# Three offset buffers, three tent slots, eight-row column chunks, and far taps and statistics moved ahead of the layer's last products

**Profiler page.** One profiled execution on the slowest core, in us unless ns is written; L12 is line 12 of the kernel. 1 busy time (PEld: TensorE's weight loads), 2 busy tenths in 40 slices (PEclk: granted clock), 3 DMA queues, 4 the chain that ended last, 5 costly groups with the idle time before them and its releaser, 6 DMA issues.

```text
span 905.5 us, 30232 instructions
## 1 busy us (share of the span) xinstructions
PE 652.5 (72%) x13944; PEld 452.1 (50%) x13944; DVE 592.2 (65%) x823; ACT 462.5 (51%) x623; POOL 124.3 (14%) x187
## 2 busy tenths in 40 slices
PE   2409999999987486877787388567776876809493
PEld 1104555567854365655565255346655655605252
DVE  6894062211336978888887444798888888577365
ACT  3505424432332767768776141577777668532423
POOL 6000000000033113122210004222122111000000
PEclk9758999999999889898899779979999898958796
DMA  4000000000058866476543008956667555000002
GB/s 155 0 0 2 2 3 3 3 16 4 17 156 264 292 221 205 182 250 206 183 173 127 1 3 200 344 191 226 240 225 233 174 185 205 10 2 3 1 4 94
DMA packets 27754, 108.73 MB, mean 120 GB/s; under 512 B 10100, under 2 KB 14836, under 8 KB 23528
## 3 DMA queue, kind: packets, MB, share of 16 engines
q0 software_dynamic: 13376, 86.80, 28.5%
q1 hardware_dynamic: 14248, 19.97, 6.9%
HBM read 91.84 MB, written 19.65 MB: 123 GB/s over the span
## 4 chain that ended last, share of the span: by engine, by line
DVE 30%; PE 28%; DMA 21%; ACT 8%; issue 7%; POOL 3%; SPq 2%; DVEq 0%; ACTq 0%; POOLq 0%
DMA arena<-offsets_by_batch 17%; PE psum L1222 13%; DVE arena L730 5%; DVE arena L731 5%; PE psum L1198 5%; DVE arena L729 4%; POOL arena L1484 3%; PE psum L1414 3%; DVE arena L416 2%; PE psum L1269 2%; DMA offsets<-arena 2%; ACT arena L1068 2%; SPq L466 1%; PE psum L1235 1%; ACT arena L1067 1%
## 5 line engine op out<-in xcount | busy, mean ns | idle before, releaser
L1302 PE MATMUL psum<-arena 64*64 64x297 f32 (+4 forms) x4512 | 244.1, 367 | 111.0 <-ACT arena L1078 58.3
L1302 PEld LDWEIGHTS psum<-arena 64*64 64x64 f32 x4512 | 186.6, 146 | 167.7 <-issue 102.1
L1056 ACT ACTIVATE arena<-arena 128x2304 f32<-128x2304 f32 (+1 forms) x32 | 71.7, 2242 | 121.3 <-DMA arena<-offsets_by_batch 121.3
L1484 POOL DMA_DIRECT2D arena<-offsets_by_batch x128 | 77.7, 620 | 286.2 <-DVE arena L731 271.7
L1222 PE MATMUL psum<-arena 32*32 32x512 f32 x3456 | 115.1, 597 | 0.3 <-DVE arena L653 0.3
L1269 PE MATMUL psum<-arena 32*32 32x512 f32 x2304 | 83.1, 616 | 21.3 <-issue 15.5
L729 DVE SCALAR_TENSOR_TENSOR arena<-arena 128x792 f32<-128x792 f32 (+3 forms) x96 | 92.4, 963 | 7.8 <-ACT arena L1068 7.4
L1222 PEld LDWEIGHTS psum<-arena 32*32 32x32 f32 x3456 | 73.6, 103 | 39.9 <-issue 13.0
L730 DVE SCALAR_TENSOR_TENSOR arena<-arena 128x792 f32<-128x792 f32 (+3 forms) x96 | 92.2, 960 | 0.0
L731 DVE SCALAR_TENSOR_TENSOR arena<-arena 128x792 f32<-128x792 f32 (+3 forms) x96 | 92.2, 960 | 0.0
L1078 ACT ACTIVATE arena<-psum 128x792 f32<-128x792 f32 (+1 forms) x96 | 82.5, 860 | 9.0 <-PE psum L1307 8.2
(11 more groups left out here) (137 smaller groups left out, 621.1 us busy)
## 6 DMA issues: line engine op xcount, KB each, us to landing
arena<-offsets_by_batch POOLq DMA_DIRECT2D x112, 576.0 KB, 8.1
arena<-offsets_by_batch POOLq DMA_DIRECT2D x16, 624.0 KB, 7.4
offsets<-arena SPq DMA_DIRECT2D x32, 256.0 KB, 10.7
offsets_by_batch<-offsets SPq DMA_DIRECT2D x184, 24.0 KB
columns<-arena POOLq DMA_DIRECT2D x8, 320.0 KB, 6.7
arena<-columns POOLq DMA_DIRECT2D x8, 320.0 KB, 11.3
arena<-in_x SPq DMA_DIRECT2D x4, 512.0 KB, 5.3
out<-arena SPq DMA_DIRECT2D x8, 256.0 KB, 2.2
```

The costliest lines, as they stand in the source:

```text
L1302: ins = t_.matmul(ps_t(s, bank + r, first * K * w, many * K * w), window, ap(g_at(unit, d0) + first * TW + s * w, [[GS + TW, many], [SLOTS ...
L1484: g.dma_start(cols(in_at(n, 0), 2 * in_rows(n) * W, 64 * r + 32 * half, 32), bass.AP(batch_d.tensor, 2 * (4 * r * NB + n) * INS, [[0, QW / ...
```

**Timings so far.**

| what | value |
|---|---|
| median of 3 runs | 912.49 us (911.18 to 913.99) |
| the profiled execution | 907.34 us, its span in the trace 905.5 us |
| busy in the span: PE, DVE, ACT, POOL | 72%, 65%, 51%, 14% |
| granted TensorE clock, mean | 0.898 of full |
| DMA, mean over the span | 120 GB/s |
| share of the chain of waits: transfer of the arranged offsets to the arena | 17% |
| mean of one: ACT L1056, L1067, L1068, L1078 | 2242, 881, 884, 860 ns |
| mean of one: DVE L723, L729, L730, L731 | 1370, 963, 960, 960 ns |

**Computes.**

```python
def deform_conv(x, w, b, ow, ob):
    off = conv2d(x, ow, ob).reshape(Bn, K, 2, Hh, Ww)          # K = 9 taps
    cy = iy + dy + off[:, :, 0]; cx = ix + dx + off[:, :, 1]
    y0 = floor(cy); x0 = floor(cx); wy = cy - y0; wx = cx - x0
    samp = gather(y0, x0, (1-wy)*(1-wx)) + gather(y0, x0+1, (1-wy)*wx) \
         + gather(y0+1, x0, wy*(1-wx)) + gather(y0+1, x0+1, wy*wx)
    return einsum('bckhw,ock->bohw', samp, w) + b

def group_norm1(x, gamma, beta):                               # over c, h, w of an image
    ...
h = relu(group_norm1(deform_conv(x, w1, b1, ow1, ob1), g1, be1)) + x
h = relu(group_norm1(deform_conv(h, w2, b2, ow2, ob2), g2, be2)) + h
```

**Modification.** The offset buffers become three, the ring of tents three slots, and the column buffers hold at most nine rows instead of 17, with eight chunks instead of four. A load of batch `n` waits for the tents of batch `n - 3`. The far taps of a layer are counted, and the statistics of five of its eight chunks are taken, right after the last batch's tents; those of the other three follow the shared rows that they need. If a far tap is treated, the statistics are taken again after it.

```diff
-CHUNKS = [(0, 17), (17, 33), (33, 49), (49, 64)]
-CHUNK_ROWS = 17
+NCHUNK = NB // 2
+CHUNKS = [(8 * c + 1 if c else 0, min(8 * c + 9, H)) for c in range(NCHUNK)]
+CHUNK_ROWS = 9
...
-        RING = 4
+        RING = 3
         IN = BIG
-        G = IN + 4 * INS
+        INK = 2 * KR * W
+        IN_AT = (IN, IN + 2 * INS, IN + 2 * INS + INK)
+        G = IN_AT[2] + INK
...
-            return IN + n % 2 * 2 * INS + axis * in_rows(n) * W
+            return IN_AT[n % 3] + axis * in_rows(n) * W
...
-                sp.wait_ge(s_g, UNITS * L + NU * (NB - 1))
+                sp.wait_ge(s_g, UNITS * L + NU * (NB - 2))
...
+            def chunk_stats(src, ch):
+                return v.bn_stats(cols(STAT + 6 * ch, 6), cols(src + ch * CH, CH))
...
-                far_link(v.tensor_tensor(own, own, ap_ps(1, [[W, BR], [1, W]]),
-                                         ALU.add), last=True)
+                far_link(v.tensor_tensor(own, own, ap_ps(1, [[W, BR], [1, W]]), ALU.add))
+                for ch in range(NCH):
+                    ins = chunk_stats(YA, ch)
+                far_link(ins, last=True)
...
-                add_shared_rows(L, NM - 2)
-                add_shared_rows(L, NM - 1)
+                many = far_taps(L)
+                dve.wait_ge(s_yd, (NM - 1) * L + NM - 3)
+                for ch in range(NM - 3):
+                    chunk_stats(YA, ch)
+                for j in (NM - 2, NM - 1):
+                    add_shared_rows(L, j)
+                    dve.wait_ge(s_yd, (NM - 1) * L + j)
+                    chunk_stats(YA, j - 1)
                 dve.wait_ge(s_yc, NM * (L + 1))
-                far_samples(L)
-                channel_stats(YA, [s_yc] * 4, NM * (L + 1), vec(f"db{L}"))
+                link(chunk_stats(YA, NM - 1))
+                far_samples(L, many)
+                channel_stats(vec(f"db{L}"))
...
-                if c < 2:
-                    pool.wait_ge(s_xs[c], 64 * (L + 1))
-                else:
-                    pool.wait_ge(s_zv, NB * L + 4 * (c - 1))
+                pool.wait_ge(s_xs[0], 64 * (L + 1))
+                if c >= 2:
+                    pool.wait_ge(s_xs[1], 64 * (L + 1))
+                    pool.wait_ge(s_zv, NB * L + 2 * (c - 1))
...
-                if n >= 2:
-                    pool.wait_ge(s_g, UNITS * L + NU * (n - 1))
+                if n >= 3:
+                    pool.wait_ge(s_g, UNITS * L + NU * (n - 2))
...
-                    if n in (4, 8):
-                        load_windows(L, n // 4 + 1)
+                    if n >= 4 and n % 2 == 0:
+                        load_windows(L, n // 2)
```

More of the change, by code:

```diff
@@ L182, in build @@
         XIN = place(N)
-        XA = T_PAD[0]
         INS = ER * W
         GS = ER * TW
-        RING = 4
+        RING = 3
         IN = BIG
-        G = IN + 4 * INS
+        INK = 2 * KR * W
+        IN_AT = (IN, IN + 2 * INS, IN + 2 * INS + INK)
+        assert (NB - 1) % 3 == 0
+        G = IN_AT[2] + INK
         YA = G + RING * 3 * GS
-        assert YA + N <= XA
+        XA = YA + N
+        assert T_PAD[0] <= XA and XA + XN <= T_PAD[3]
         SAMP = XA + XN
@@ L274, in build @@
         s_ds = [sem(f"bounded_offsets_stored_{m}") for m in range(4)]
-        s_in = [sem("even_offsets_loaded"), sem("odd_offsets_loaded")]
+        s_in = [sem(f"offsets_loaded_{i}_of_three") for i in range(3)]
         s_ar = [sem(f"offsets_arranged_{i}_of_four") for i in range(4)]
@@ L330, in build @@
         T0, T1, T2, T3, T4, T5 = T_HID
-        FSEL, FW = IN + 2 * INS, IN + 2 * INS + P
+        FSEL, FW = IN_AT[2], IN_AT[2] + P
         FO = FW + P
@@ L339, in build @@
         assert FACC + BPX <= G and FCONV + 2 * K * P <= YA
-        FALL = IN
+        FALL = IN_AT[1]
         FKEY = FALL + P * 8
@@ L346, in build @@
         FTAP = FNUMBER + K * BLK
-        assert FNUMBER + 5 * K * BLK <= IN + 2 * INS
+        assert FNUMBER + 5 * K * BLK <= IN_AT[2]
         REGION = 2 * CR
@@ L379, in in_at @@
         def in_at(n, axis):
-            return IN + n % 2 * 2 * INS + axis * in_rows(n) * W
+            return IN_AT[n % 3] + axis * in_rows(n) * W
         def in_count(L, n):
-            return 64 * (NB // 2 * L + n // 2 + 1)
+            return 64 * ((NB + 2 - n % 3) // 3 * L + n // 3 + 1)
         def arranged(L, n):
@@ L527, in link, with channel_stats @@
                 dve.wait_ge(s_v, count[0])
[L529 to L535, removed]
+            def chunk_stats(src, ch):
+                return v.bn_stats(cols(STAT + 6 * ch, 6), cols(src + ch * CH, CH))
+            def channel_stats(shift=None):
                 link(v.bn_aggr(cols(MV, 2), cols(STAT, 6 * NCH)))
@@ L556, in norm_coefficients @@
                 v.tensor_tensor(cols(NC_ + 1, 1), beta, cols(NC_ + 3, 1), ALU.subtract).then_inc(s_coef, 1)
-            channel_stats(XIN, s_x, 16)
+            for ch in range(NCH):
+                if ch % 2 == 0:
+                    dve.wait_ge(s_x[ch // 2], 16)
+                ins = chunk_stats(XIN, ch)
+            link(ins)
+            channel_stats()
             dve.wait_ge(s_const, 16)
@@ L737, in spread_windows @@
                 c, parts = window_rows(n)
-                dve.wait_ge(s_zc[c % 2], 128 * L + 64 * (c // 2 + 1))
+                dve.wait_ge(s_zc[c % 2], 64 * (NCHUNK // 2 * L + c // 2 + 1))
                 dve.wait_ge(s_un, UNITS * L + NU * max(n - 1, 0))
@@ L848, in far_block, with far_taps @@
                 own = ap(YA + blk * W, [[BLK * W, BR], [1, W]])
-                far_link(v.tensor_tensor(own, own, ap_ps(1, [[W, BR], [1, W]]),
-                                         ALU.add), last=True)
-            def far_samples(L):
+                far_link(v.tensor_tensor(own, own, ap_ps(1, [[W, BR], [1, W]]), ALU.add))
+                for ch in range(NCH):
+                    ins = chunk_stats(YA, ch)
+                far_link(ins, last=True)
+            def far_taps(L):
                 dve.wait_ge(s_fb, 32 * (L + 1))
@@ L874, in far_samples @@
                 dve.wait_ge(s_any, L + 1)
-                many = loaded(dve, COUNT, 0, K * BLK)
+                return loaded(dve, COUNT, 0, K * BLK)
+            def far_samples(L, many):
                 with dve.If(many > 0):
@@ L1052, in distances @@
             def distances(L, n):
-                act.wait_ge(s_in[n % 2], in_count(L, n))
+                act.wait_ge(s_in[n % 3], in_count(L, n))
                 tx = cols(in_at(n, 0), in_rows(n) * W)
@@ L1486, in load_batch @@
                                             [[0, QW // 2], [2 * NB * INS, 4], [1, 2 * in_rows(n) * W]])
-                                    ).then_inc(s_in[n % 2], 16)
+                                    ).then_inc(s_in[n % 3], 16)
             pool.wait_ge(s_zp, 64)
```

**Forecast.** It took a loop through two offset buffers to bound the batches, and afterwards the ring of three tent slots; 912.5 less 23 in the batches and 16 at the layers' ends gave 873.5, say 873 us, range 862 to 893.

**After the run.** New time over old: 0.9702, so faster.

The kernel after takes 884.91 us (median of 4 runs, 884.30 to 886.09) against 911.88 us before (4 runs): a ratio of 0.9702, with a 95% interval of 0.9682 to 0.9722, or 27.0 us less. The profiled execution took 886.09 us, its span 884.2 us, with a mean granted clock of 0.894.

A forecast was written before the change was run, and what follows sets the result against it.

The forecast's parts named there:

- the layer's end: After a layer's last batch: far taps and five statistics chunks fit into VectorE's 8.38 us idle, saving 8 us a layer.
- the ring of three: In the batches: the three tent slots bound once the transfer wait goes, each batch a loop of 11.1 us.
- The load's wait: Before a batch's distances: ScalarE's 3.01 us wait for the offset transfer goes, as a third buffer gives loads a batch more.
- What binds then: In the batches: the three-slot tent loop gives 23.6 us a pair, 1.6 less, so 23 us in both layers.
- The forecast's loop: Per batch: distances 2.2 us, y terms 1.6, tents 2.7, spreading 1.4, TensorE's unit 2.35, copy 0.9; 11.1 us.
- about 1 us: In each pair of batches: the 4.16 us contraction delaying the second unit, plus the rows' copy, together add this much.
- VectorE's floor: In the batches: VectorE's own work takes about 11.0 us a batch, nearly the same as the 11.1 us loop.
- The way to the other side: In the batches: VectorE held the full 4.16 us behind the contraction, 27 us a pair, 922 us; chance of slower 0.03.

**Why the prediction was right, and where it was off.**

**What the kernel gained, and from where.** The change took 27.0 us off 911.9, to 884.9 us. The forecast had 873 us and a range of 862 to 893: the direction was right, and so was the layer's end. In the batches it was right that the transfers' wait goes and that the ring of three then binds, but what that leaves of a gain was put too high: 10.6 us came where 23 were forecast. The main cause of the measured gain is therefore the layer's end, 16.1 us of it in the traces. With that part alone the kernel took 894.2 us against 911.4, 17 us less; with the offset buffers, tent slots and column chunks alone it took 898.4 us, 13 us less. The two halves add up to the whole within the intervals.

**The layer's end, forecast 8 us a layer, 16 in both: right.** VectorE used to wait 8.4 us for the last rows and then count far taps and take the statistics. Now it does the far taps and five of the eight chunks in that wait. From the last shared rows to the aggregation of the statistics the trace has 2.4 us where it had 10.6 in the first layer, and 2.4 where it had 10.3 in the second.

**The load's wait, forecast to go: right.** Before, ScalarE lost 53.0 us in the first deformable layer to transfers of the arranged offsets, in 14 waits. After, from 300 to 490 us, it waits for none of them. In the second layer 62.4 us in 12 waits became one wait of 9.3 us, before the first batch. The halved column chunks, with twice the loads, show up in no wait of the chain inside the batches.

**What binds then, forecast 23.6 us a pair of batches, 23 us gained in both layers: too good.** It is the mis-sized term. A pair takes 24.15 us in the steady stretch, 24.4 over all, and from the first pair to the last in both layers the gain is 10.6 us. Three things were wrong in the sum:

1. The forecast's loop runs once a batch: distances, y terms, tents (the bilinear weights), spreading, TensorE's first unit, its copy. It added up to 11.1 us, with TensorE's first unit at 2.35 us. In an odd batch the unit takes that, and the batch 11.3. In an even batch the unit takes 3.9 us, and the batch 12.9. TensorE stands idle 4.0 us before it, and the granted clock, 1.00 before, is 0.50 in the unit's first 1.5 us (1.2 GHz, the lower of its two levels) and back at 1.00 (2.4 GHz) in the contraction behind it. With matmuls added in the idle time, which nothing reads, the same unit took 2.35 us at a clock of 1.00, beside transfers just as busy. The page "TensorE: Matmul & The Clock Gate" of the Trainium skill describes this in its section "What's actually happening": the array's gate passes half of the clock pulses after idle time and all of them after activity. By that rule the slow unit is the price of the gap; the trace agrees, with 0.50 after 3.99 us of idle. The trace of the kernel before already had such units, 6.07 us for two in a row at 0.62, and the forecast took the faster figure for all.
2. The contraction was added to the one loop as "about 1 us". It does not lengthen that loop: the 1.6 us by which an even batch is longer than an odd one are the slow unit's. It has a loop of its own, through the second unit: spreading 1.4 us, the slow unit 3.9, the contraction 4.0 and the second unit, 11.5 us in all with the gaps, then 5.9 us of copies and y terms queued on ScalarE, distances, y terms and tents, 24.2 us from spreading to spreading. The forecast's loop (12.9 and 11.3 us) is 24.2 us too. With ScalarE's distances moved ahead of the first unit's copy the steady pair stayed at 24.1 us; with the contraction moved behind the third unit it stayed at 23.8; with both moved it fell to 21.5 us and the kernel to 845.1 us. So the main cause of the small gain is that the order of work around three tent slots closes two loops of nearly equal length, 24.1 and 23.8 us when each is left alone, where VectorE needs 21.5. The second loop adds at most 0.3 us to a pair; what it does is hide every gain in the first. That the depth of three closes them is read from the waits in the code; no run varied the depth alone.
3. All seven pairs of a layer were counted alike. The first pair lost: 25.1 us from batch 1 to batch 3 of the first layer, where it had been 24.2, and 24.3 for 23.9 in the second. The ring already binds there: batch 1 takes 11.5 us in both layers, where it had been 9.2, and with the distances moved ahead it takes 9.2 again.

Of the 12.4 us that are missing, 14 steady pairs at 24.15 for 23.6 us make 7.7. The slower pairs make nearly 4 more (25.1 and 25.2 us at the start of the first layer, 24.3 to 24.9 in the second), and rounding the rest.

**VectorE's floor, forecast 11.0 us a batch: nearly right.** With both loops open VectorE is busy in 23.93 of 24.00 us and sets the pace, and a batch is 10.5 to 11.0 us. So three slots are enough for that pace with this order of work. The new buffers with a ring of four were not tried: by the layout in the code 123 of the arena's 53,200 columns are free, and a slot takes 2,574 (three tents of 39 x 22).

**The way to the other side, a pair of 27 us behind the contraction and 922 us in all: did not come.** The ring does hold VectorE up, but for 2.6 us a pair against its own pace, and not so long as to lose what the loads' wait gave back.

**What to carry to other kernels.**

When a buffer is added and paid for with another ring's depth, follow every path that now closes through the shallower ring, each engine's queue order included; two loops of nearly equal length hide each other, and taking 2 us from one shows little until the other is opened as well. Here 2.6 us a pair, 40 us of 885, lay in where one ScalarE instruction and one group of matmuls (with the copy that follows it) stand in their queues, and the order cost no memory. Work that needs no late data, such as counting or partial statistics, is best put into the last wait of a stage: its gain can be read off the timeline before it is tried, and here 8.2 and 7.9 us came in the traces where 8 a layer were forecast.

**What the runs showed of the hardware.**

The low clock was granted after 4.0 us without matmuls, and in the kernel with the distances and the contraction both moved after 2.7 us, with the idle stretch itself still recorded at 1.00 and 0.86; a group of 48 matmuls right behind it took 3.9 us for 2.35, 1.6 us on a path that returns seven times a layer. Matmuls with no use, put into the gap, kept the clock at 1.00, but 64 of them took 3.5 us and were on the path themselves, and the timed gain stayed inside the interval. And executions of the same code differed by 4 to 5 us in when batch 1 of the first layer begins (309.98 us with the old end put back against 314.55, the code up to there being the same): one trace against one other is no measure for a difference of that size.
